# A decoder layer on one Trainium2 core: work moved across three stage borders, and GpSimd's first partition maximum called early

## The chip, the cores and the metric

The kernel runs on one core of a Trainium2 chip. The metric is device time in microseconds (us) of one execution. Below, PE is the matrix engine, DVE the vector engine, ACT the scalar engine, POOL is GpSimd, and SP the engine that issues the DMA transfers; each runs its own list of instructions in order and waits on semaphores.

## The reference

One decoder layer on x of 32 batches x 256 tokens x 256 features: windowed self-attention, cross-attention to 120 context rows, and a quantised feed-forward network, each behind a layer norm and with its residual added. The change touches the seams of the feed-forward part:

```python
def _L0_ffn_ref(x, w_gate, w_up, w_down):
    def act_qdq(x):
        qmax = 2.0 ** (ACT_BITS - 1) - 1.0
        scale = jnp.maximum(jnp.max(jnp.abs(x)) / qmax, 1e-12)
        return jnp.clip(jnp.round(x / scale), -qmax - 1.0, qmax) * scale
    ...
    x = act_qdq(x)
    up = act_qdq(x @ lpbq_dequant(w_up).T)
    gate = act_qdq(x @ lpbq_dequant(w_gate).T)
    sig = fixed_qdq_u16(jax.nn.sigmoid(gate))
    gate = act_qdq(gate * sig)
    o = act_qdq(gate * up)
    return o @ lpbq_dequant(w_down).T
```

Each `act_qdq` takes the largest absolute value of a whole tensor before anything can be scaled. That is why the feed-forward part falls into stages: at each border all engines wait for one maximum over the free axis (DVE), one over the 128 partitions (POOL), and a short chain that turns it into a scale (DVE).

## The kernel before

**Blocks.** The program is a row of blocks. At the end of a block every engine drains, POOL counts the others in and releases all of them. The blocks are: preparation; attention (a software pipeline over the 32 batches); the gate and up stage; the product maximum (the "F" stage); and the down projection.

**Tokens.** The feed-forward part works on NG = 16 groups of 512 tokens. A group's product (`products`) is 3 pairs of PSUM banks, 12 matmuls of 512 columns each, 36 in all; the 8 banks make 4 pairs, so PE can be 4 pairs ahead of whoever empties them (`free_of`).

**Gate and up block.** ACT rounds a group of the normalised input (`split`), DVE makes its low half (`low`), SP stores both halves (`store_x`), PE multiplies by the gate weights for q = 0..15, ACT copies the result out of PSUM (`copy`), DVE takes two maxima of it (`gate_maxima`), and SP stores the later groups (`store_raw`). Then comes the scale of the gate and the "top gate step": DVE and ACT work out the gate's largest product from its top value (`TOP`, `TSIG` on the statistics tile) and set the flag `needed`, which every engine reads (`when_needed`) before it goes on. For q = 16..31 PE multiplies by the up weights, its operands read back by `load_x` into 4 buffers (XBUFS); ACT and DVE meanwhile quantise the gate and its sigmoid.

**F block.** PE computes the up products of 12 groups again (`REDONE`, q = 32..43), ACT scales them to 16 bits (L1538), and DVE multiplies and takes the maximum (L1553), twice per group. Four spilled groups come back by DMA instead (L1508, L1532).

**Down block.** Per group DVE makes the product in two halves (`product`, L1634), ACT the high part (L1622), DVE the low part (`low`, L1642), PE 72 matmuls of 256 columns into 4 banks (`body`, L1675 to L1677), and DVE adds the residual (`add`, L1651).

The end of the gate half of the block reads, on ACT and on SP:

```python
for c in range(3):
    copy(NG, c)
act.wait_ge(main.s_all, 3)
act.activation(st(TOP), st(ALL), ACT.Identity, bias=magic[:, 0:1], scale=st(C_G)).then_inc(s_tg, 1)
...
for q in range(NG, NG + XBUFS):
    load_x(q)
```

Of the kernel before, what the change touches and what calls it, by code (L numbers as in the profile page):

```python
# [18 lines left out]
F32 = mybir.dt.float32  # L19
# [11 lines left out]
P = 128  # L31
# [102 lines left out]
def decoder_kernel(nc, x, ctx_in, mask, w_self, b_self, w_cross, b_cross, w_gate, w_up, w_down, out):  # L134
# [15 lines left out]
    with top:  # L150
# [43 lines left out]
        shift = sb("shift", [P, 1], F32, att)  # L194
        s_wload = sem("weights_loaded")
# [245 lines left out]
        with nc.Block() as block:  # L441
# [543 lines left out]
            def _(pool):  # L985
# [41 lines left out]
                pipeline(pool, body)  # L1027

# [47 lines left out]
        XBUFS = 4  # L1076

# [61 lines left out]


        with ExitStack() as c1:
# [55 lines left out]
            with nc.Block() as block:  # L1197

                @block.sync
                def _(sp):  # L1200
# [42 lines left out]
                    for q in range(NG, NG + XBUFS):  # L1243
                        load_x(q)
# [23 lines left out]
                @block.tensor  # L1268
                def _(pe):
                    for r in range(4):  # L1270
                        pe.wait_ge(s_xl, r + 1)
                        products(pe, r, r, 1, lambda c: free_of(pe, 3 * r + c - 4) if 3 * r + c >= 4 else None)
                    with pe.Fori(1, NG // 4, 1) as p:
                        for r in range(4):
                            pe.wait_ge(s_xl, p * 4 + (r + 1))
                            products(pe, r, r, 1, lambda c: pe.wait_ge(s_copy, p * 12 + (3 * r + c - 3)))
                    for q in range(NG, 2 * NG):
                        pe.wait_ge(s_xld[q % XBUFS], 16 * ((q - NG) // XBUFS + 1))
                        products(pe, q, q % XBUFS, 0, lambda c: free_of(pe, 3 * q + c - 4))

                @block.scalar
                def _(act):
# [55 lines left out]
                    for c in range(3):  # L1338
                        copy(NG, c)
# [3 lines left out]
                    act.activation(st(TSIG), st(TOP), ACT.Sigmoid, scale=st(S_G)).then_inc(s_tg, 1)  # L1343
                    with when_needed(act):
# [138 lines left out]
        with ExitStack() as c2:  # L1483
# [10 lines left out]
            with nc.Block() as block:  # L1494
# [20 lines left out]
                @block.tensor  # L1515
                def _(pe):
                    for q in range(2 * NG, 2 * NG + len(REDONE)):
                        pe.wait_ge(s_xld[q % XBUFS], 16 * ((q - NG) // XBUFS + 1))
                        products(pe, q, q % XBUFS, 0, lambda c: free_of(pe, 3 * q + c - 4))
# [44 lines left out]
        with ExitStack() as c3:  # L1564
# [17 lines left out]
            with nc.Block() as block:  # L1582
# [42 lines left out]
                def _(dve):  # L1625
# [29 lines left out]
                    for n in range(NG + 1):  # L1655
                        if n < NG:
                            product(n, 0)
                            product(n, 1)
                            low(n, 0)
                            low(n, 1)  # L1660
# [4 lines left out]
                def _(pe):  # L1665
# [14 lines left out]
                    for n in range(2):  # L1680
                        body(n, n, True)
# [32 lines left out]
```

## Time and profile before

| what | value |
|---|---|
| median of 3 runs | 1829.22 us (1828.81 to 1834.48) |
| the profiled execution, its own time | 1832.92 us |
| its span, first to last instruction | 1831.1 us |
| mean granted PE clock | 0.955 of full |
| PE / DVE / ACT / POOL busy | 86% / 88% / 65% / 50% of the span |
| attention block, about | 78 to 1279 us |
| gate and up block | 1279 to 1571 us |
| F block | 1571 to 1692.5 us |
| down block | 1692.5 to 1831 us |

A row of the timeline gives the start, the duration, engine and line, the operation with the tiles that it writes and reads, and in brackets the idle time of that engine just before and what ended it. A busy share is an average, and the feed-forward stages have different limits, so each border has to be read by itself. The clock column of a stretch is the share of full speed (2.4 GHz) that PE was granted; 0.50 is 1.2 GHz.

### The profile page before, as it was taken

The numbers are of one execution on the slowest core, as the hardware profiler recorded it, in microseconds if no ns is written. First come the engines' busy times: TensorE is split into PE (matmuls) and PEld (weight loads), VectorE is DVE, ScalarE is ACT, GpSimd is POOL, SyncE is SP. The second block draws the span as 40 slices with busy tenths as digits, with TensorE's granted clock in tenths as the row PEclk, the third lists the DMA queues.
The fourth block names the chain that finished last, engine by engine and source line by source line (L and its number), as shares of the span: only waits on it lengthen the run. The fifth ranks groups of instructions, "written<-read, shape, count | busy, mean of one in ns | idle before, by whom it ended". The sixth has DMA issues, their size and how long they took to land. (4 is left out here: it accounts for less than half of the span.)

```text
span 1831.1 us, 51868 instructions
## 1 busy us (share of the span) xinstructions
PE 1580.2 (86%) x20148; PEld 1223.0 (67%) x20148; DVE 1607.5 (88%) x2767; ACT 1194.9 (65%) x2041; POOL 917.6 (50%) x891
## 2 busy tenths in 40 slices
PE   0179999999999999999999999985899999686899
PEld 0157888888888888888888888863344344332788
DVE  5658999999999999999999999974699699799887
ACT  0046778787777777777777777764565699543332
POOL 5025877787787777878778777874000000000000
PEclk9789999999999999999999999986899999898899
DMA  3034443434344343444444434321347537462465
GB/s 100 12 98 114 128 123 109 133 113 122 109 128 127 106 134 116 118 118 122 131 111 128 122 110 121 103 84 51 142 177 302 214 135 265 180 219 79 166 228 180
DMA packets 226025, 246.20 MB, mean 134 GB/s; under 512 B 51696, under 2 KB 184064, under 8 KB 225792
## 3 DMA queue, kind: packets, MB, share of 16 engines
q1 hardware_dynamic: 225792, 243.02, 42.0%
q8 instruction: 154, 2.52, 0.6%
q14 instruction: 79, 0.65, 0.1%
HBM read 137.11 MB, written 99.35 MB: 129 GB/s over the span
## 5 line engine op out<-in xcount | busy, mean ns | idle before, releaser
L1012 POOL TENSOR_TENSOR self_p_lo<-self_p,self_p_hi 128x512 f16<-128x512 f32 x256 | 297.1, 1161 | 112.0 <-ACT self_p L738 111.8
L998 POOL TENSOR_TENSOR cross_u<-cross_y,cross_mx 128x480 f32<-128x480 f32 x256 | 252.9, 988 | 136.0 <-DVE cross_mx L865 135.0
L1012 POOL TENSOR_TENSOR cross_p_lo<-cross_p,cross_p_hi 120x512 f16<-120x512 f32 x256 | 297.1, 1161 | 6.0 <-ACT cross_p L738 6.0
L1135 PE MATMUL banks<-x_hl,w_gu_t 128*128 128x512 f16 x528 | 204.1, 387 | 46.2 <-PEq L1197 15.3
L1065 POOL PARTITION_ALL_REDUCE stats<-stats x5 | 1.8, 357 | 416.3 <-DVE stats L1058 403.1
L736 ACT ACTIVATE self_p_hi<-banks 128x512 f16<-128x512 f32 x256 | 152.3, 595 | 84.6 <-PE banks L606 84.5
L1136 PE MATMUL banks<-x_hl,w_gu_t 128*128 128x512 f16 x528 | 204.4, 387 | 0.0
L1137 PE MATMUL banks<-x_hl,w_gu_t 128*128 128x512 f16 x528 | 204.0, 386 | 0.0
L736 ACT ACTIVATE cross_p_hi<-banks,shift 120x512 f16<-120x512 f32 x256 | 179.2, 700 | 15.2 <-PE banks L606 14.7
L851 DVE SCALAR_TENSOR_TENSOR self_u<-banks,self_mx 128x512 f32<-128x512 f32 x256 | 177.0, 691 | 8.8
L846 DVE TENSOR_REDUCE self_mx<-banks 128x4 f32<-128x512 f32 x256 | 174.3, 681 | 10.1 <-PE banks L572 9.5
L738 ACT ACTIVATE cross_p<-banks,shift 120x512 f32<-120x512 f32 x256 | 181.2, 708 | 0.0
L865 DVE TENSOR_REDUCE cross_mx<-cross_y 128x4 f32<-128x480 f32 x256 | 167.2, 653 | 8.8
L858 DVE SCALAR_TENSOR_TENSOR cross_y<-banks,mask_c 128x480 f32<-128x480 f32 x256 | 165.6, 647 | 5.5 <-PE banks L590 5.5
L606 PE MATMUL banks<-ident,cross_u 128*120 128x128 f32 x1024 | 157.6, 277 | 7.3 <-ACT cross_p L738 5.0
L606 PE MATMUL banks<-ident,self_u 128*128 128x128 f32 x1024 | 154.6, 273 | 1.2 <-ACT self_p L738 1.2
L738 ACT ACTIVATE self_p<-banks 128x512 f32<-128x512 f32 x256 | 154.2, 602 | 0.0
L567 PE MATMUL banks<-mask_b,ident_b 128*64 128x512 bf16 x512 | 104.7, 406 | 50.2 <-DVE self_u L851 44.4
L1135 PEld LDWEIGHTS banks<-x_hl,w_gu_t 128*128 128x128 f16 x528 | 52.5, 99 | 115.3 <-issue 20.3
L606 PEld LDWEIGHTS banks<-ident,cross_u 128*120 128x120 f32 x1024 | 120.4, 140 | 9.5 <-POOL cross_u L998 6.8
L1675 PE MATMUL banks<-w_down_t,x_hl 128*128 128x256 f16 x384 | 105.8, 276 | 23.1 <-DVE o_lo L1642 23.1
L635 PE MATMUL banks<-v,self_p_hi 128*64 128x17 f16 x2048 | 119.8, 177 | 4.2 <-DVE self_o L883 1.0
(212 smaller groups left out, 5239.3 us busy)
## 6 DMA issues: line engine op xcount, KB each, us to landing
q_stack<-q_scratch SPq DMA_DIRECT2D x192, 128.0 KB, 2.7
q_scratch<-q_t SPq DMA_DIRECT2D x64, 256.0 KB, 2.7
x_scratch<-x SPq DMA_DIRECT2D x64, 256.0 KB, 2.1
x_hl<-x_parts_scratch SPq DMA_DIRECT2D x28, 512.0 KB, 5.0
k_blk<-k_scratch SPq DMA_DIRECT2D x192, 64.0 KB, 2.7
raw_gate_scratch<-stage SPq DMA_DIRECT2D x16, 768.0 KB, 3.3
slot_in<-raw_gate_scratch SPq DMA_DIRECT2D x16, 768.0 KB, 4.2
up_scratch<-f_up SPq DMA_DIRECT2D x12, 768.0 KB, 4.1
```

Source lines behind the costliest of these rows:

```text
L606: last = pe.transpose(att_.t_bank[0:n, q * P:(q + 1) * P], att_.u[:, kk % 2, q * n:(q + 1) * n], ident[:, :])
L736: act.activation(att_.p_hi[0:n, kk % 4, :], att_.t_bank[0:n, :], ACT.Exp, bias=bias, scale=scale).then_inc(att_.s_hi, 1)
L738: act.activation(att_.p32[0:n, kk % 2, :], att_.t_bank[0:n, :], ACT.Exp, bias=bias, scale=scale).then_inc(att_.s_p32, 1)
L846: dve.tensor_reduce(out=A.mx[:, r, :], in_=s3, axis=AX.X, op=ALU.max).then_inc(A.s_max, 1)
L851: dve.scalar_tensor_tensor(out=A.u[:, r, :].rearrange("p (h n) -> p h n", h=HU), in0=s3, scalar=SHIFT / LOGIT, in1=wide(A.mx[:, r, :], P), ...
L858: dve.scalar_tensor_tensor(out=y3, in0=C.s_bank[:, 0:HU * CTX].rearrange("p (h n) -> p h n", h=HU), scalar=LOGIT, in1=mask_c[:, t2, :].uns ...
L865: dve.tensor_reduce(out=C.mx[:, r2, :], in_=y3, axis=AX.X, op=ALU.max).then_inc(C.s_max, 1)
L998: pool.tensor_tensor(C.u[:, r, :].rearrange("p (h n) -> p h n", h=HU), C.y[:, r, :].rearrange("p (h n) -> p h n", h=HU), C.mx[:, r, :].uns ...
L1012: pool.tensor_tensor(att_.p_lo[0:n, kk % 4, :], att_.p32[0:n, kk % 2, :], att_.p_hi[0:n, kk % 4, :], ALU.subtract).then_inc(att_.s_lo, 1)
L1135: pe.matmul(bank, w_gu_t[:, k, 0, cols], hi, start=k == 0, stop=False)
L1136: pe.matmul(bank, w_gu_t[:, k, 0, cols], lo, start=False, stop=False)
L1137: last = pe.matmul(bank, w_gu_t[:, k, 1, cols], hi, start=False, stop=k == NC - 1)
```

## The change

Five edits, all at block or stage borders; no arithmetic on the data changes and no matmul is added.

1. **POOL** calls the maximum over partitions once at the end of the attention block, on a constant column (`half`) into a new 4-byte column (`largest`) that nothing reads.
2. **SP** issues three of the four operand loads for the up products inside the last three rounds of the gate loop, each behind that round's stores (EARLY = 3).
3. **ACT** does the top gate step ahead of the three copies of group 16.
4. **PE** does the first of the repeated products (q = 32) at the end of the gate and up block instead of at the start of the F block.
5. **Down block, first group:** DVE makes the first half's low part before the second half's product, and PE starts on the first half (m = 0..2 for all four banks) as soon as that is there.

```diff
@@ attention block, POOL
                 pipeline(pool, body)
+                pool.partition_all_reduce(largest[:, :], half[:, 0:1], P, RMAX)
@@ helper
+        def repeated(pe, q):
+            pe.wait_ge(s_xld[q % XBUFS], 16 * ((q - NG) // XBUFS + 1))
+            products(pe, q, q % XBUFS, 0, lambda c: free_of(pe, 3 * q + c - 4))
@@ gate and up block, SP
                         if g >= NG // 2:
                             store_raw(g, 0)
                             store_raw(g, 1)
-                    for q in range(NG, NG + XBUFS):
+                        if g >= NG - EARLY:
+                            load_x(g + EARLY)
+                    for q in range(NG + EARLY, NG + XBUFS):
                         load_x(q)
@@ gate and up block, PE
                         products(pe, q, q % XBUFS, 0, lambda c: free_of(pe, 3 * q + c - 4))
+                    repeated(pe, 2 * NG)
@@ gate and up block, ACT
-                    for c in range(3):
-                        copy(NG, c)
                     act.wait_ge(main.s_all, 3)
                     act.activation(st(TOP), st(ALL), ACT.Identity, bias=magic[:, 0:1], scale=st(C_G)).then_inc(s_tg, 1)
                     act.wait_ge(s_tg, 2)
                     act.activation(st(TSIG), st(TOP), ACT.Sigmoid, scale=st(S_G)).then_inc(s_tg, 1)
+                    for c in range(3):
+                        copy(NG, c)
@@ F block, PE
-                    for q in range(2 * NG, 2 * NG + len(REDONE)):
-                        pe.wait_ge(s_xld[q % XBUFS], 16 * ((q - NG) // XBUFS + 1))
-                        products(pe, q, q % XBUFS, 0, lambda c: free_of(pe, 3 * q + c - 4))
+                    for q in range(2 * NG + 1, 2 * NG + len(REDONE)):
+                        repeated(pe, q)
@@ down block, DVE
                             product(n, 0)
+                            if n == 0:
+                                low(n, 0)
                             product(n, 1)
-                            low(n, 0)
+                            if n > 0:
+                                low(n, 0)
                             low(n, 1)
@@ down block, PE
-                    for n in range(2):
-                        body(n, n, True)
+                    for h in range(2):
+                        pe.wait_ge(s_olo, h + 1)
+                        for t in range(GT):
+                            bank = banks[t][:, 0:D]
+                            for m in range(PM * h, PM * (h + 1)):
+                                ...
+                            if h == 1:
+                                last.then_inc(s_down, 1)
+                    body(1, 1, True)
```

How the instructions stand on ACT where the gate half ends, before; the tile `stage` takes the copies out of PSUM, `stats` holds the scales, and `needed` is the flag:

```order
L1303 ACTIVATE stage<-banks 128x1024 [waits raw_pair_done,gate_piece_maxima_ready,raw_stored_0]
L1303 ACTIVATE stage<-banks 128x1024 [waits raw_pair_done] x2
L1341 ACTIVATE stats<-stats,magic 128x1 [waits maximum_over_partitions_ready]
L1343 ACT_TABLE_LOAD
L1343 ACTIVATE stats<-stats 128x1 [waits top_gate_steps]
L1194 TENSOR_LOAD needed [waits gate_pass_flag_ready]
```

The same place on ACT in the changed program, whose lines are numbered a little higher:

```order
L1349 ACTIVATE stats<-stats,magic 128x1 [waits maximum_over_partitions_ready]
L1351 ACT_TABLE_LOAD
L1351 ACTIVATE stats<-stats 128x1 [waits top_gate_steps]
L1313 ACTIVATE stage<-banks 128x1024 [waits raw_pair_done,gate_piece_maxima_ready,raw_stored_0]
L1313 ACTIVATE stage<-banks 128x1024 [waits raw_pair_done] x2
L1201 TENSOR_LOAD needed [waits gate_pass_flag_ready]
```

The three copies of group 16 have moved from ahead of the two small steps to behind them; the read of the flag is still last.

On SP, the last three rounds of the gate loop before; `x_hl` are the operand buffers, `x_parts_scratch` and `raw_gate_scratch` lie in HBM:

```order
L1210 DMA x_parts_scratch<-x_hl 128x2048 [waits x_lo_ready]
L1224 DMA raw_gate_scratch<-stage 128x1536 [waits raw_pair_copied] x2
L1218 DMA x_hl<-x_parts_scratch 128x2048 [waits raw_pair_done,x_parts_stored_0]
L1218 DMA x_hl<-x_parts_scratch 128x2048 [waits raw_pair_done,x_parts_stored_1]
L1218 DMA x_hl<-x_parts_scratch 128x2048 [waits raw_pair_done,x_parts_stored_2]
L1218 DMA x_hl<-x_parts_scratch 128x2048 [waits raw_pair_done,x_parts_stored_3]
```

The same stretch of SP in the changed program:

```order
L1231 DMA raw_gate_scratch<-stage 128x1536 [waits raw_pair_copied] x2
L1225 DMA x_hl<-x_parts_scratch 128x2048 [waits raw_pair_done,x_parts_stored_0]
L1217 DMA x_parts_scratch<-x_hl 128x2048 [waits x_lo_ready]
L1231 DMA raw_gate_scratch<-stage 128x1536 [waits raw_pair_copied] x2
L1225 DMA x_hl<-x_parts_scratch 128x2048 [waits raw_pair_done,x_parts_stored_1]
L1217 DMA x_parts_scratch<-x_hl 128x2048 [waits x_lo_ready]
L1231 DMA raw_gate_scratch<-stage 128x1536 [waits raw_pair_copied] x2
L1225 DMA x_hl<-x_parts_scratch 128x2048 [waits raw_pair_done,x_parts_stored_2]
L1225 DMA x_hl<-x_parts_scratch 128x2048 [waits raw_pair_done,x_parts_stored_3]
```

The loads into buffers 0, 1 and 2 now stand one behind each round's raw stores, instead of all behind the last one.

On POOL, the end of the attention block and what follows, before; the row without a tile is the switch of POOL's configuration that the partition maximum needs:

```order
L988 TENSOR_TENSOR ln_rstd<-ln_var_plus_eps,half 128x2 [waits ln3_statistics_steps]
L441 UNCONDITIONAL_BRANCH
L1372 UNCONDITIONAL_BRANCH [waits barrier_Pool_Activation_PE_DVE_SP_gather]
L1065 ISA
L1065 ISA stats<-stats 128x1 [waits maximum_over_free_axis_ready] x3
```

The same place on POOL in the changed program:

```order
L989 TENSOR_TENSOR ln_rstd<-ln_var_plus_eps,half 128x2 [waits ln3_statistics_steps]
L1029 ISA
L1029 ISA largest<-half 128x1
L442 UNCONDITIONAL_BRANCH
L1382 UNCONDITIONAL_BRANCH [waits barrier_Pool_Activation_PE_DVE_SP_gather]
L1067 ISA stats<-stats 128x1 [waits maximum_over_free_axis_ready] x3
```

The switch and one call now stand ahead of the block's end, and the first call that counts has no switch in front of it.

## Rows read from the trace of the kernel before

**Rows 1.** Busy time by stretch: gate, up, F, down; then clock, DMA share, GB/s.

```profile
1310.00:1400.00 90.00, 90.00 (x419) 40.79 (x417) 85.02 (x59) 59.32 (x59) 0.00 (x0) 1.00 0.57 210
1476.00:1555.00 79.00, 79.00 (x366) 35.27 (x365) 78.65 (x61) 76.18 (x52) 0.00 (x0) 1.00 0.59 206
1582.00:1690.00 108.00, 87.59 (x389) 38.54 (x387) 104.33 (x63) 46.62 (x41) 0.00 (x0) 0.92 0.46 170
1704.00:1827.00 123.00, 123.00 (x1129) 110.16 (x1126) 101.36 (x120) 41.53 (x28) 0.00 (x0) 1.00 0.59 201
```

**Rows 2.** Timeline, all engines, from the attention block's end to the first rounding.

```profile
1272.53 0.69 POOL L988 TENSOR_TENSOR ln_rstd<-ln_var_plus_eps,half 128x2 f32<-128x2 f32 x1 [9.50 <-DVE ln_minus_mean L901]
...
1279.29 0.88 SPq L1204 DMA_DIRECT2D slot_in<-h_scratch  x2
...
1279.58 0.19 DVE L1058 TENSOR_REDUCE stats<-h_max 128x1 f32<-128x32 f32 x1
1286.40 0.38 POOL L1065 PARTITION_ALL_REDUCE stats<-stats  x1 [13.18 <-issue]
...
1287.58 1.15 ACT L1287 ACTIVATE sigmoid<-slot_in,stats 128x1024 int16<-128x1024 f32 x1 [10.80 <-DVE stats L1053]
```

**Rows 3.** Line L1065 (POOL, whole run), then L1204's first load: time to landing.

```profile
L1065 POOLq MODIFY_POOL_CONFIG  x2: 11/11/11, 1279.3 to 1279.3; - x2
...
DMA to landing us min/median/max: 4.6/4.6/4.6
```

**Rows 4.** Timeline from the gate half's end to the up half's start.

```profile
1423.46 0.61 PE L1135 MATMUL banks<-x_hl,w_gu_t 128*128 128x512 f16 x1 [6.62 <-DMA x_hl<-x_parts_scratch]
1424.03 0.35 POOL L1065 PARTITION_ALL_REDUCE stats<-stats  x1 [1.08 <-DVE stats L1058]
...
1434.21 0.38 ACT L1341 ACTIVATE stats<-stats,magic 128x1 f32<-128x1 f32 x1
...
1435.90 0.29 ACT L1343 ACTIVATE stats<-stats 128x1 f32<-128x1 f32 x1
...
1437.83 0.15 DVE L1448 TENSOR_SCALAR needed<-stats 128x1 int32<-128x1 f32 x1
...
1439.31 1.02 ACT L1303 ACTIVATE stage<-banks 128x1024 f32<-128x1024 f32 x1 [3.12 <-PE banks L1137]
```

**Rows 5.** Timeline across the border from the up half to the F block.

```profile
1555.35 0.38 PE L1137 MATMUL banks<-x_hl,w_gu_t 128*128 128x512 f16 x1
...
1559.54 2.35 DVE L1403 TENSOR_REDUCE up_max<-banks 128x1 f32<-128x1024 f32 x2
...
1568.71 1.82 DVE L1419 SCALAR_TENSOR_TENSOR kept_products<-gate,stats,sigmoid 128x1536 int16<-128x1536 int16 x1 [0.33 <-ACT sigmoid L1326]
...
1571.01 0.59 PE L1135 MATMUL banks<-x_hl,w_gu_t 128*128 128x512 f16 x1 [15.28 <-PEq L1197]
...
1575.26 1.11 ACT L1538 ACTIVATE f_up<-banks,stats 128x1024 int16<-128x1024 f32 x1 [6.65 <-PE banks L1137]
...
1581.59 3.36 DVE L1553 CUSTOM_DVE_ANT_0 f_o<-kept_products,f_up 128x3072 uint8<-128x3072 int16 x1 [11.05 <-ACT f_up L1538]
```

**Rows 6.** Timeline of the down block's start: DVE, ACT, PE.

```profile
1692.83 3.55 DVE L1634 SCALAR_TENSOR_TENSOR slot_in<-kept_products,stats,stage 128x1536 int16<-128x1536 int16 x2 [0.55 <-PEq L1494]
1694.68 1.48 ACT L1622 ACTIVATE x_hl<-slot_in 128x1536 f16<-128x1536 int16 x1 [17.69 <-DVE slot_in L1634]
...
1697.92 0.96 DVE L1642 TENSOR_TENSOR o_lo<-slot_in,x_hl 128x1536 f16<-128x1536 int16 x1 [0.68 <-ACT x_hl L1622]
...
1698.94 0.39 PE L1675 MATMUL banks<-w_down_t,x_hl 128*128 128x256 f16 x1 [23.11 <-DVE o_lo L1642]
```

**Rows 7.** Busy time by stretch, two restarts of PE after long idle; the clock stands third last.

```profile
1290.60:1294.00 3.40, 3.32 (x8) 1.19 (x9) 0.71 (x2) 1.31 (x2) 0.00 (x0) 0.50 0.96 306
1698.90:1703.60 4.70, 4.66 (x22) 3.22 (x23) 4.31 (x3) 2.71 (x2) 0.00 (x0) 0.50 0.00 0
```

**Rows 8.** Timeline of PE in the up half: its one wait for a bank.

```profile
1470.67 0.39 PE L1135 MATMUL banks<-x_hl,w_gu_t 128*128 128x512 f16 x1 [3.47 <-DVE up_max L1403]
```

More of the change, by code:

```diff
@@ L194, in decoder_kernel @@
         shift = sb("shift", [P, 1], F32, att)
+        largest = sb("largest", [P, 1], F32, att)
         s_wload = sem("weights_loaded")
@@ L1076, in decoder_kernel @@
         XBUFS = 4
+        EARLY = 3
         ffn = top.enter_context(ExitStack())
@@ L1678, in body @@
                             last.then_inc(s_down, 1)
-                    for n in range(2):
-                        body(n, n, True)
+                    for h in range(2):
[3 more added lines that the diff above has]
+                            for m in range(PM * h, PM * (h + 1)):
+                                hi = o_hi[:, 0, m * GRP + t * P:m * GRP + (t + 1) * P]
+                                lo = o_lo[:, 0, m * GRP + t * P:m * GRP + (t + 1) * P]
+                                pe.matmul(bank, hi, w_down_t[:, m, 0, :], start=m == 0, stop=False)
+                                pe.matmul(bank, lo, w_down_t[:, m, 0, :], start=False, stop=False)
+                                last = pe.matmul(bank, hi, w_down_t[:, m, 1, :], start=False, stop=m == NM - 1)
+                            if h == 1:
+                                last.then_inc(s_down, 1)
+                    body(1, 1, True)
                     with pe.Fori(1, NG // 2, 1) as q:
```

## The prediction, made before the changed kernel ran

> **What bounds the kernel now.** I read the busy time by stretch first, because the page's 86% for PE and 88% for DVE average over stages with different limits. In [rows 1] the gate stretch and the down stretch keep PE busy for the whole of their length (90.00 of 90.00 and 123.00 of 123.00 us at full clock): PE sets the pace there. In the F stretch it is DVE (104.33 of 108.00). In the up stretch DVE (78.65 of 79.00) leads, with PE level only because it is held back by banks. So a stage's end moves with the engine that paces it, and what can be saved lies at the borders, where that engine waits. Then I read the timeline at each border and looked for the wait that ends last.
>
> Border A, attention to gate [rows 2]: DVE hands its maximum to POOL at 1279.77 (1279.58 + 0.19), POOL starts only at 1286.40, with 13.18 us of idle time that nothing in the profile explains, and ACT's first rounding starts at 1287.58. Border B, gate to up [rows 4]: POOL has the second maximum at 1424.38 (1424.03 + 0.35), but ACT's small step stands behind three copies and starts at 1434.21; the flag is written at 1437.83 and the up half starts with ACT's copy at 1439.31. PE itself waited 6.62 us for operands, until 1423.46. Border C, up to F [rows 5]: PE ends the up products at 1555.7, idles 15.28 us until the block's border, and DVE waits 11.05 us for the first recomputed group. Border D, F to down [rows 6]: PE waits for DVE's second low part until 1698.94.
>
> **The sum is made against the profiled execution: 1832.9 us of its own, 1831.1 of span.** The median of the three runs is 1829.2, 3.7 lower, and I subtract the same saving from it.
>
> **Term A, the early partition maximum: 2.1 us.** In [rows 3] POOL's configuration is switched at 1279.31, and the first maximum starts 7.1 us later, 6.6 us after its input was there; the later call of [rows 4] sat idle for 1.08 us only, and for DVE. So the first call costs 6.6 to 7.1 us once. Moved ahead, switch and call follow POOL's last work, which ends at 1273.22 [rows 2]: the load ends at 1279.8 to 1280.3, the call 0.38 later, at 1280.2 to 1280.7. That is past the old border: the block now waits for POOL. A border costs 0.48 us (DVE's last end 1570.53 to PE's 1571.01 in [rows 5]), so SP issues the input loads at 1280.7 to 1281.2 instead of 1279.29. These become what ends last: the first lands 4.6 us after its issue [rows 3], at 1285.3 to 1285.8, while the scale is ready by about 1283 (0.29 us from load to DVE, 0.64 for the maximum, then the 0.8 from 1286.78 to 1287.58). ACT starts 1.8 to 2.3 us earlier; I take 2.1, not the 6.6 that leave the chain. PE paces the gate half, so its start carries through. Bounds: 3.7 if the border does not wait for POOL (1287.58 against 1279.29 + 4.6), 0.9 if PE's clock, 0.50 at its restart [rows 7], rises at the same moment as before, so that half of the lead is lost.
>
> Here the Trainium skill has a price: GPSIMD Engine Reference, section 2.1, says that the first call to a freshly loaded kernel pays about 6 us (5.95 measured) that no instruction in a profile shows. The rows agree in kind, with 6.6 to 7.1; by the page's figure the border would come at 1280.0, term A would be 2.9 and the time 1807.3.
>
> **Term B, ACT's step ahead of the copies and the early loads: 9.8 us.** The step needs POOL's maximum, at 1424.38, and the gate's scale, which DVE writes before it. It then starts at 1424.42 in place of 1434.21, 9.79 earlier, and everything from there to the flag is a chain of the same small instructions: flag at 1428.0, up half at 1429.5. That holds only if the three copies fit in between, and this is what the loads are for. They are issued one per round behind the raw stores, so group 16's operands are there when PE ends group 15 at about 1416.9, instead of 6.6 us later; PE goes on at full clock, 48 matmuls for 4 pairs at 0.215 us [rows 1] end at 1427.2. ACT's second step ends at 1426.4 (1435.90 + 0.29 less 9.79), and its copies follow to about 1429.2 with nothing to wait for. Behind the loads on SP stand the next round's stores; a load's own waits (PE done with the group four back, that buffer stored) are met a round earlier, so they are held for an issue of about half a microsecond. DMA was 0.57 busy in this half [rows 1]. The cover ends with the stage's start; what follows moves along. Bounds: 9.8 above; 8.8 if ACT reads the flag only after its third copy (1429.2 against 1428.2).
>
> **Term C, q = 32 ahead of the border: 7.6 us.** PE is free from 1555.7. Its three pairs need DVE's maxima of the pairs four back; the latest of the three is the first of the two that start at 1559.54 [rows 5], so it is done by about 1563.6, ahead of DVE's last requantisation (1570.53): the border is not delayed. ACT then scales at once, 3 x 1.0 from 1570.9, and DVE starts at 1574.0 instead of 1581.59. The stage stays DVE's. Next in line is the first spilled group, whose load waits behind the fourth recomputed group: PE now does three groups in the block before it instead of four, 7.75 us less (36 x 0.215), so that wait moves along too. Bounds: 7.6 and, with PE's restart at half clock lasting as long as the longer one in [rows 7], 6.9.
>
> **Term D, the down block's start by halves: 1.6 us.** By [rows 6]: first product ends 1694.64, high part 1696.16, low part now at once, 1697.15; PE starts at 1697.2, 1.7 earlier. The price is on DVE: the second product waits behind the low part, which waits 1.5 us for ACT, so group 1's second low part ends at 1707.4 (two products of 1.74 start to start, 1.48, 0.96). PE's group 0, 22 matmuls at half clock in 4.70 [rows 7] and 50 at 0.109 [rows 1], ends at 1707.35: just covered. Before, group 1 started at 1698.94 + 10.15 = 1709.1. From there PE is continuous; DVE was busy 101.36 of 123.00. Bounds: 1.7, and 0.9 with the clock rising at the old moment.
>
> Sum: 2.1 + 9.8 + 7.6 + 1.6 = 21.1. 1832.9 - 21.1 = 1811.8 for that execution, **1829.2 - 21.1 = 1808.1 for the median**. Bounds together: 17.5 to 22.8, so 1806.4 to 1811.7.
>
> **Rivals.**
> - *Border A gives nothing*: the later border and a slow first load eat it. For it: the load must take 6.3 us instead of 4.6. 19.0 saved, 1810.2. Chance 0.08.
> - *The early call does not spare the later one* (the switch or its load is paid again after the border). Against it: the built program has one switch only. Then A is a loss of 1.5, the time 1811.7. Chance 0.04.
> - *Operands come no earlier* because SP is held up among the stores. PE then starts group 16 at 1423.46, 8 matmuls in 3.4 us and 40 at 0.215, its fourth pair is done at 1435.5, and B is 3.8: 1814.1. Chance 0.05.
> - *F takes it back*: DVE's later waits (3.7 us idle in [rows 1]) grow by what it starts earlier: 1815.7. Against it: the load chain moves by 7.75. Chance 0.05.
> - *Slower: PE falls to half clock in the up half.* PE starts that half without its old lead, and it needs 7.75 us a group where DVE needs about 7.85 (78.65 us for ten groups). [Rows 8] shows one wait for a bank, 3.47 us; a spell at half clock as in [rows 7] loses 1.7 us of matmuls. TensorE: Matmul & The Clock Gate, "A second HAM failure mode", says that PE idling between groups for cycling PSUM banks lets the clock swing and costs throughput; that speaks against a change that lets PE catch up with the banks. But PE waits only when 4 pairs, 10.3 us of work, lie finished ahead. To end over 0.3% slower, PE would have to lose 21.1 + 5.5 us beyond that lead and the up half's slack, some 16 spells or more in 16 groups: 1834.7. Chance 0.02.
>
> 0.3% (5.5 us, the width of the three runs) is about what a measurement of this kernel can tell from no change.
>
> **How the numbers follow.** The forecast holds 0.74, the rivals 0.24, and 0.02 is for several terms failing together into no change. All cases but the last rival and that one are faster by more than 0.3% (under 1823.7): faster 0.96, same 0.02, slower 0.02. The range takes the bounds, 1806.4 to 1811.7, and reaches to the first three rivals on the slow side and to the scatter of a median on the fast side: 1804.5 to 1814.
>
> **What would show it.** A: POOL's early call ending at 1280.2 to 1280.7, the first load issued about 1281, ACT's first rounding ended by a DMA and not by DVE. B: no PE idle at the gate's end, ACT's small step directly behind POOL's second maximum. C: DVE's first F instruction some 3.5 us after the border. D: PE's second group without a gap. Wrong would be: a load in F or A that grows, PE at half clock in the up half, or POOL holding the border past 1282.

## The result, and the profile of the changed kernel

The changed kernel was measured in three jobs, each against the kernel before on the same chip:

| job | before, median (runs) | changed, median (runs) | ratio, 95% interval |
|---|---|---|---|
| first, the one forecast | 1831.97 us (5) | 1816.57 us (5) | 0.9919 [0.9901, 0.9938] |
| second (`again`) | 1832.26 us (23) | 1812.20 us (5) | 0.9882 [0.9862, 0.9901] |
| third (`again_2`) | 1830.82 us (11) | 1810.91 us (6) | 0.9877 [0.9853, 0.9901] |

It is faster by 15.4 us in the first job, and by 20.1 and 19.9 in the others. The forecast was 1808.1, with a range to 1814.0 and a saving of 21.1; the first job's time lies 8.5 us above it.

The first profile of the changed kernel (own time 1816.29, span 1814.5, granted clock 0.957; PE 87%, DVE 89%, ACT 66%, POOL 51% busy) against that of before, stretch by stretch; each stretch runs from the row above to its own, and the stretches add up to the span.

| stretch ends with | before, us | changed, us | difference | predicted |
|---|---|---|---|---|
| end of DVE's last input maximum (attention) | 1277.50 | 1282.90 | +5.40 | 0 |
| ACT's first rounding | 10.08 | 6.70 | -3.38 | A: -2.1 |
| PE's second gate group | 12.56 | 13.66 | +1.10 | in A |
| DVE's first up maximum | 139.39 | 129.60 | -9.79 | B: -9.8 |
| DVE's last requantisation of the block | 131.01 | 131.03 | 0 | 0 |
| DVE's first F instruction | 11.05 | 3.47 | -7.58 | C: -7.6 |
| end of DVE's last F instruction | 108.86 | 107.85 | -1.01 | 0 |
| DVE's first product of the down block | 2.38 | 2.38 | 0 | 0 |
| the span's end | 138.30 | 136.92 | -1.38 | D: -1.6 |

So behind the attention block 22.0 us were saved in this pair of profiles, where 21.1 had been forecast, and the attention block, in which only POOL's last instruction is new, took 5.4 back. That the two figures lie so close is in part luck: the F block of this profile of before was long, and against the second one (`before_again`, in the table below) the same stretch saves 19.1.

Timeline of the changed kernel at border A, which answers to [rows 2]:

```profile
1277.93 0.69 POOL L989 TENSOR_TENSOR ln_rstd<-ln_var_plus_eps,half 128x2 f32<-128x2 f32 x1 [9.50 <-DVE ln_minus_mean L902]
...
1282.21 0.69 DVE L956 TENSOR_REDUCE h_max<-banks 128x1 f32<-128x512 f32 x1 [4.36 <-ACT h_t L799]
1284.27 0.38 POOL L1029 PARTITION_ALL_REDUCE largest<-half  x1 [5.65 <-issue]
1284.94 6.19 SPq L1211 DMA_DIRECT2D slot_in<-h_scratch  x3
...
1285.52 0.35 POOL L1067 PARTITION_ALL_REDUCE stats<-stats  x1 [0.87 <-DVE stats L1060]
...
1289.60 1.15 ACT L1297 ACTIVATE sigmoid<-slot_in,stats 128x1024 int16<-128x1024 f32 x1 [7.42 <-DMA slot_in<-h_scratch]
```

The unexplained wait now stands ahead of the constant's maximum and is 5.65 us long; the maximum that counts waits 0.87 for DVE only. ACT's rounding is ended by a DMA and no longer by DVE, 4.66 us after the load's issue, as forecast.

Borders B, C and D of the changed kernel, from its timeline, answering to [rows 4 to 6]:

```profile
1427.14 0.35 POOL L1067 PARTITION_ALL_REDUCE stats<-stats  x1 [1.09 <-DVE stats L1060]
1427.52 0.39 ACT L1349 ACTIVATE stats<-stats,magic 128x1 f32<-128x1 f32 x1 [6.49 <-POOL stats L1067]
1429.22 0.29 ACT L1351 ACTIVATE stats<-stats 128x1 f32<-128x1 f32 x1
1429.42 2.83 ACT L1313 ACTIVATE stage<-banks 128x1024 f32<-128x1024 f32 x3
1431.16 0.15 DVE L1458 TENSOR_SCALAR needed<-stats 128x1 int32<-128x1 f32 x1
1432.85 2.35 DVE L1413 TENSOR_REDUCE up_max<-stage 128x1 f32<-128x1024 f32 x2 [1.54 <-ACT stage L1313]
...
1562.06 1.82 DVE L1429 SCALAR_TENSOR_TENSOR kept_products<-gate,stats,sigmoid 128x1536 int16<-128x1536 int16 x1 [0.33 <-ACT sigmoid L1336]
1567.35 3.36 DVE L1562 CUSTOM_DVE_ANT_0 f_o<-kept_products,f_up 128x3072 uint8<-128x3072 int16 x1 [3.47 <-ACT f_up L1547]
...
1677.58 1.82 DVE L1643 SCALAR_TENSOR_TENSOR slot_in<-kept_products,stats,stage 128x1536 int16<-128x1536 int16 x1 [0.55 <-PEq L1504]
1680.95 0.96 DVE L1651 TENSOR_TENSOR o_lo<-slot_in,x_hl 128x1536 f16<-128x1536 int16 x1 [1.55 <-ACT x_hl L1631]
1681.96 0.40 PE L1699 MATMUL banks<-w_down_t,x_hl 128*128 128x256 f16 x1 [23.07 <-DVE o_lo L1651]
```

ACT's small step starts 0.03 us behind POOL's second maximum, the three copies follow without a wait, and the flag comes 3.67 behind that maximum (13.45 in [rows 4]). DVE's first F instruction waits 3.47 us where it waited 11.05 [rows 5]. PE starts the down block 4.38 us behind DVE's first product, 6.11 in [rows 6].

Busy time by stretch, changed kernel; the first four answer to [rows 1], the last three are restarts of PE (the clock stands third last):

```profile
1312.00:1402.00 90.00, 90.00 (x419) 40.79 (x417) 85.12 (x59) 58.40 (x59) 0.00 (x0) 1.00 0.57 210
1469.00:1548.00 79.00, 79.00 (x364) 34.68 (x363) 78.65 (x61) 76.16 (x52) 0.00 (x0) 1.00 0.59 206
1568.00:1675.00 107.00, 85.58 (x388) 37.97 (x386) 104.34 (x63) 46.35 (x41) 0.00 (x0) 0.93 0.45 167
1688.00:1810.00 122.00, 122.00 (x1120) 109.36 (x1119) 103.59 (x122) 44.41 (x30) 0.00 (x0) 1.00 0.60 202
1292.70:1296.30 3.60, 3.60 (x9) 1.33 (x10) 0.69 (x1) 1.23 (x2) 0.00 (x0) 0.50 0.96 306
1682.00:1686.70 4.70, 4.70 (x23) 3.33 (x24) 3.15 (x3) 1.48 (x1) 0.00 (x0) 0.50 0.01 3
1602.20:1605.40 3.20, 2.81 (x7) 1.04 (x8) 3.20 (x3) 2.35 (x3) 0.00 (x0) 0.50 0.95 297
```

Each stage's pace is as before, and in this stretch of the up half PE was granted full clock throughout.

### The profile page after: what moved, and what is told of

The parts are those of the page before. It is cut to its first block and busy times, and to the rows that moved or that the text cites. A ratio compares the mean times of both kernels' runs of the same rounds, so it can differ in the third digit from the quotient of the medians.

```text
span 1814.5 us, 51869 instructions
## 1 busy us (share of the span) xinstructions
PE 1581.8 (87%) x20148; PEld 1225.3 (68%) x20148; DVE 1608.6 (89%) x2767; ACT 1193.6 (66%) x2041; POOL 917.3 (51%) x892
## 5 line engine op out<-in xcount | busy, mean ns | idle before, releaser
L847 DVE TENSOR_REDUCE self_mx<-banks 128x4 f32<-128x512 f32 x256 | 174.5, 682 | 10.4 <-PE banks L573 9.8
L607 PEld LDWEIGHTS banks<-ident,self_u 128*128 128x128 f32 x1024 | 120.4, 142 | 2.9 <-issue 1.4
L638 PE MATMUL banks<-v,self_p_lo 128*64 128x17 f16 x2048 | 120.8, 177 | 0.0
```

What stands on the lines that cost most here:

```text
L607: last = pe.transpose(att_.t_bank[0:n, q * P:(q + 1) * P], att_.u[:, kk % 2, q * n:(q + 1) * n], ident[:, :])
L847: dve.tensor_reduce(out=A.mx[:, r, :], in_=s3, axis=AX.X, op=ALU.max).then_inc(A.s_max, 1)
```

## Experiments

Two theories for the missing microseconds: CHANCE, the attention block's length moves by itself, with the places where PE is granted 0.50; and CALL, the early partition maximum lengthens that block. A third question came up on the way: whether the F block gives part of term C back. The table holds what each profile showed, in us: the attention block's end; its tail, from the end of DVE's fourth last input maximum to that of the last; from there to PE's second gate group; the F block from DVE's first to last instruction; and the stretch behind the attention block (span less its end).

| kernel | median (runs) | ratio, 95% | attention end | tail | second gate group | F | behind |
|---|---|---|---|---|---|---|---|
| before, profile of the forecast | | | 1277.5 | 61.6 | 22.6 | 108.9 | 553.6 |
| before_again | 1832.74 (12) | 1.0000 [0.9988, 1.0012] | 1277.6 | 61.6 | 22.6 | 106.4 | 550.7 |
| changed, first profile | 1816.57 (5) | 0.9919 [0.9901, 0.9938] | 1282.9 | 64.5 | 20.4 | 107.9 | 531.6 |
| again | 1812.20 (5) | 0.9882 [0.9862, 0.9901] | 1282.7 | 64.5 | 20.3 | 108.0 | 531.7 |
| again_2 | 1810.91 (6) | 0.9877 [0.9853, 0.9901] | 1282.1 | 64.4 | 20.6 | 107.8 | 531.7 |
| no_early_max | 1813.56 (6) | 0.9901 [0.9881, 0.9920] | 1277.2 | 61.6 | 22.6 | 108.9 | 534.6 |
| no_early_max_2 | 1816.11 (5) | 0.9903 [0.9875, 0.9930] | 1280.2 | 63.5 | 23.8 | 108.1 | 535.1 |
| early_max_only | 1827.74 (12) | 0.9976 [0.9965, 0.9988] | 1279.0 | 61.5 | 19.1 | 106.3 | 547.2 |
| early_max_only_2 | 1830.14 (12) | 0.9984 [0.9967, 1.0001] | 1274.1 | 62.1 | 19.3 | 106.7 | 547.6 |
| order_back | 1812.11 (5) | 0.9877 [0.9861, 0.9893] | 1281.8 | 62.3 | 19.3 | 109.4 | 533.1 |
| loads_back | 1816.08 (5) | 0.9896 [0.9880, 0.9912] | 1279.0 | 63.7 | 20.2 | 107.6 | 538.3 |
| repeat_back | 1819.76 (6) | 0.9915 [0.9900, 0.9930] | 1281.1 | 63.8 | 20.5 | 106.1 | 537.5 |
| repeat_back_2 | 1817.64 (6) | 0.9912 [0.9885, 0.9938] | 1283.2 | 64.5 | 20.3 | 106.4 | 538.2 |
| halves_back | 1812.85 (5) | 0.9877 [0.9858, 0.9896] | 1276.3 | 61.6 | 19.2 | 108.6 | 532.8 |
| busy_tail | 1808.51 (6) | 0.9863 [0.9839, 0.9888] | 1276.2 | 59.8 | 21.5 | 108.7 | 533.2 |
| busy_gate | 1809.82 (6) | 0.9878 [0.9853, 0.9903] | 1280.9 | 64.5 | 17.3 | 106.9 | 527.9 |
| busy_borders | 1806.88 (6) | 0.9856 [0.9829, 0.9883] | 1282.7 | 64.4 | 17.4 | 108.2 | 528.6 |
| busy_gate_tail | 1809.15 (5) | 0.9871 [0.9844, 0.9897] | 1276.4 | 59.8 | 18.5 | 109.3 | 530.9 |

### Both kernels again, and the early call by itself

`again`, `again_2` and `before_again` change nothing.

> The changed kernel, nothing altered. The two profiles so far differ by 16.6 us of span; read by stage, the borders and the F block gained 22.0 and the attention block, which holds no edited instruction but POOL's last one, ended 5.4 later (DVE's last input maximum ends at 1282.9 against 1277.5). Theory CHANCE: that 5.4 is where the granted clock happened to stand at 0.50 in the attention block's last 80 us; another execution draws anew. Then this profile's attention end lies anywhere between about 1277 and 1283, and the ratio to the kernel before tends to 22.0 us saved, 0.988, within the scatter of a few us. Theory CALL: POOL's early call, or its code, lengthens the attention block each time. Then the attention end is again at 1282 to 1283 and the ratio again 0.992.

> The kernel before, nothing altered. CHANCE: its attention end moves by some us against 1277.5, and the stretches at clock 0.50 in the last 80 us of that block lie elsewhere. CALL: attention end within 1 us of 1277.5. The ratio is 1.000 by both; how far it strays is the scatter of the method.

> The changed kernel once more, nothing altered. Its two jobs gave ratios of 0.9919 and 0.9882 to the kernel before, which CHANCE explains by the attention block: its end has lain between 1276.3 and 1282.9 in ten profiles, with and without the early call (1276.3 with it). CHANCE: ratio 0.988 to 0.990, what follows the attention block 531 to 533 us, attention end anywhere in 1276 to 1283.

`no_early_max` (run twice) takes the call out of the changed kernel, `early_max_only` (twice) puts it alone into the kernel before:

```diff
                 pipeline(pool, body)
-                pool.partition_all_reduce(largest[:, :], half[:, 0:1], P, RMAX)
```

> The changed kernel without POOL's early call. By the profiles the call is worth 2.3 us at the border (3.4 less 1.1 that PE's first group gave back at half clock). CHANCE: 2.3 us slower than the changed kernel in the same job, ratio to before about 0.989 if the changed one shows 0.988; POOL's first call waits 6.6 us for its kernel again. CALL: the attention block is short again (ends 1277 to 1278), so this kernel is 3.1 us faster than the changed one, 0.989 against 0.992.

> The kernel before with POOL's early call alone. CHANCE: 2.3 us faster, ratio 0.9988, attention end anywhere in 1277 to 1283, and from that end to ACT's first rounding 6.7 us instead of 10.1. CALL: attention end at 1282 to 1283 and the time 3.1 us longer than before, ratio 1.0017.

> The changed kernel without POOL's early call, a second time. CHANCE: the attention end moves away from the 1277.2 of its first profile as readily as with the call, anywhere in 1276 to 1283, and the median lies 2 to 3 us above the changed kernel's 1811 to 1816. CALL: attention end again 1277 to 1278 as in all three profiles without the call so far, and the median no higher than the changed kernel's.

> The kernel before with the early call alone, a second time (first: ratio 0.9976, attention end 1279.0). CHANCE: ratio 0.997 to 0.999 again (2.3 to 3.5 us from the border), attention end anywhere in 1276 to 1283. CALL: attention end at 1281 to 1283 and a ratio of 1.000 to 1.002.

CALL, which has the block longer each time, falls, though not every run came as CHANCE had it. With the call alone the median was 4.5 us below the kernel before in `early_max_only` and 3.5 below in `early_max_only_2` (whose interval just reaches 1), and the attention block ended at 1279.0 and 1274.1, the second the earliest of all; without the call it ended at 1277.2 and, the second time, at 1280.2. On the other side `before_again` ended it at 1277.6 and `again` at 1282.7, both where CALL put them, and `no_early_max` was 1.4 us slower than `again` where 2.3 had been expected.

The call's own worth stands in the column of the second gate group, if profiles with a like tail are compared. Where the tail took 61.5 to 62.3 us (mean clock 0.77), that column is 22.6 three times without the call and 19.1 to 19.3 four times with it; where the tail took 63.5 to 64.5 (0.69 to 0.72), it is 23.8 once without and 20.2 to 20.6 six times with it. Term A is 3.4 in both. The plain means, 22.9 and 19.9, give 3.0 because they mix the two kinds. What parts the kinds is PE's first gate group, 9.5 to 9.6 us behind a short tail and 10.4 to 10.7 behind a long one; so the +1.10 in the first table comes with the tail and not with the call. Busy time over the first group, of the kernel before and then of `early_max_only`, both with short tails (the changed kernel's, behind a long one, is 1292.70:1303.20 further below):

```profile
1290.70:1300.15 9.45, 9.45 (x37) 3.94 (x38) 1.59 (x2) 5.24 (x6) 0.00 (x0) 0.82 0.74 255
```

```profile
1288.55:1298.10 9.55, 9.52 (x36) 3.98 (x37) 1.56 (x2) 5.29 (x6) 0.00 (x0) 0.81 0.74 254
```

The three profiles of the changed kernel all ended the block at 1282.1 to 1282.9. Each execution's time and mean clock tell that this is not so every time: in `again` and `again_2` the traced execution was the slowest of its job, at 1816.21 and 1815.68 us and clock 0.957, while seven of the eleven executions had 0.960 to 0.964 and took 1806.4 to 1812.2. Long tails (63.5 or more) are commoner with the call, eight of the twelve profiles without extra matmuls in the tail, against one of four without it; that is too few to tell from chance.

### The parts undone one by one

`order_back`: ACT's copies ahead of the step again, early loads kept. `loads_back`: all four loads behind the last round again.

```diff
+                    for c in range(3):
+                        copy(NG, c)
                     act.wait_ge(main.s_all, 3)
...
-                    for c in range(3):
-                        copy(NG, c)
```

```diff
-                        if g >= NG - EARLY:
-                            load_x(g + EARLY)
-                    for q in range(NG + EARLY, NG + XBUFS):
+                    for q in range(NG, NG + XBUFS):
```

> The changed kernel, but ACT's three copies of group 16 stand ahead of the top gate step again; the early loads stay. Read by what follows the attention block (last input maximum to the span's end), which the two profiles of the changed kernel put at 531.6 and 531.7 us. LOADS (the early operands carry term B): PE ends the third pair of group 16 about 1 us after POOL's second maximum, so the step starts some 1 to 1.5 us later and the stretch is 532.7 to 533.2. ORDER (the place of the step carries it): the step is late by most of the old 9.8, the stretch 537 or more. Attention end: CHANCE, anywhere in 1277 to 1283; CALL, at 1282 to 1283.

> The changed kernel, but SP issues all four operand loads behind the last round's stores again; the step stays ahead of the copies. LOADS: PE idles some 6.6 us at the gate's end, its fourth pair is done some 6 us later, the up half has no lead to start on, and the stretch behind the attention block is about 537.7. ORDER: the step alone gives the flag at the same place as in the changed kernel and the up half follows; the stretch is within 1 us of 531.7.

LOADS holds. With the old order DVE's first up maximum came 130.77 us behind the second gate group instead of 129.60, so the order is worth 1.2 once the operands are early. With the late loads it came at 129.70, but the up half then took 129.29 us instead of 122.38: the start was early, and the matmuls were missing behind it. Waits of ACT in `loads_back`, from the end of the gate half to that of the up half (us in total, times, longest):

```profile
ACT stage L1311 <- PE banks L1140: 7.1, 4, 2.4
```

In the changed kernel ACT has no such wait in the same stretch. So the two halves of term B are not equal: undoing the loads costs 6.9 of the 9.8 and leaves the step 2.9, undoing the step's place costs 1.2 and leaves the loads 8.6.

`repeat_back` (twice) puts q = 32 back into the F block, `halves_back` undoes the down block's start (the reverse of the change's last two pieces).

```diff
-                    repeated(pe, 2 * NG)
...
-                    for q in range(2 * NG + 1, 2 * NG + len(REDONE)):
+                    for q in range(2 * NG, 2 * NG + len(REDONE)):
```

> The changed kernel, but PE does q = 32 at the start of the F block again. STAGE: DVE's first F instruction comes 11.1 us after the border instead of 3.5, and DVE's two waits for spilled groups are what they were before (3.7 us in one profile of before, 2.3 in another, against 2.8 in the changed one), so the stretch behind the attention block is 538.5 to 540.5. Rival, COVERED: the F block takes some of it back because the first spilled group waits less when DVE is later; then 536 or less.

> The changed kernel with the down block's first group as before. STAGE: PE starts 1.7 us later behind DVE's first product (6.1 instead of 4.4), and by the second group 1.4 of it remain; the stretch behind the attention block is 533.0 to 533.4. Rival, CLOCK: the clock rises at the same moment either way, so that the earlier start was spent at 0.50 and no more than 0.9 remains: 532.6 or less.

> The changed kernel with q = 32 back at the start of the F block, a second time (first: the F block's DVE chain 106.1 us from its first instruction's start to its last one's end, against 107.8 to 109.4 in five profiles with q = 32 ahead of the border). TAKEN BACK (DVE's earlier start makes it wait longer for the second spilled group): 106.1 to 106.5 again, and the stretch behind the attention block 537 to 538, so that the edit is worth 5.5 to 6.2 and not 7.6. Rival, SCATTER (the waits for spilled groups vary by 2 to 3 us in either version): 107.5 or more, and the stretch 539 or more.

Neither STAGE nor COVERED fits `repeat_back`: 537.5 and 538.2 lie between them. DVE's first F instruction came 11.3 and 11.4 us after the border instead of 3.47, but the F block itself took 106.1 and 106.4, as TAKEN BACK said for the second run. Without q = 32 ahead of the border F took 106.1 to 106.7 in five profiles of six (108.9 in the profile of the forecast), with it 107.6 to 109.4 in eight without extra matmuls; means 106.8 and 108.3, so 1.5 of term C's 7.6 go back. Most of it lies in DVE's wait for the second spilled group: 0 to 0.13 us in those five, 0.8 to 2.0 in the eight. PE's restart behind its wait for a bank is where they part; first of the changed kernel, then of `repeat_back`, with the stretch behind it:

```profile
1602.59 0.61 PE L1138 MATMUL banks<-x_hl,w_gu_t 128*128 128x512 f16 x1 [2.61 <-ACT f_up L1547]
```

```profile
1608.42 0.39 PE L1138 MATMUL banks<-x_hl,w_gu_t 128*128 128x512 f16 x1 [2.42 <-ACT f_up L1546]
```

```profile
1608.50:1611.60 3.10, 3.10 (x15) 1.39 (x16) 3.10 (x3) 1.87 (x2) 0.00 (x0) 1.00 1.00 313
```

A matmul of 0.61 us is one at clock 0.50 (the changed kernel's 1602.20:1605.40 above), one of 0.39 is at full clock. In the 18 profiles the second wait is 0.13 or less in the six where PE stays at full clock behind that restart, and 0.79 or more in the twelve where it is granted 0.50 there, from the first matmul on or, in five of them, from 0.2 to 1.1 us behind it. The profile of the forecast is one of those five, and `busy_gate`, with q = 32 ahead of the border, is one of the six. That is a match, not a test: no run changed this restart alone, so that its clock is the way by which F takes the 1.5 back is likely and not shown.

`halves_back` reads best in its last stretch, DVE's first product to the span's end: 138.6 against 136.9, so term D is 1.7 here, and 1.1 by the means of the four profiles of kernels before the edit (137.9) and the nine with it (136.8). The stretch behind the attention block, 532.8, lies between STAGE and CLOCK and tells less, since F strays by more than the term.

### PE kept busy where its clock falls

`busy_tail` gives PE 4 matmuls of 256 columns twice in each of the attention block's last 31 units. `busy_gate` gives it 18 of 512 columns at the gate's start; `busy_borders` adds the same kind at the other two restarts; `busy_gate_tail` is the first two together. Nothing reads what these matmuls write.

```diff
+                def busy(it, k):
+                    if it.i * UNITS + k > BATCH * UNITS:
+                        for _ in range(4):
+                            pe.matmul(A.s_bank[:, 0:D], w16[:, SQ, 0, 0, 0:P], w16[:, SQ, 0, 0, :], start=True, stop=True)
...
+                        busy(it, k)
                         weighted_values(C, it, k)
...
+                        busy(it, k)
                         transposes(C, it, k)
@@ busy_gate: helper; gate and up block, PE
+        def busy(pe, bank, n):
+            for _ in range(n):
+                pe.matmul(psum[:, bank, :], w_down_t[:, 0, 0, 0:P], w_down_t[:, 0, :, :].rearrange("p h d -> p (h d)"),
+                          start=True, stop=True)
...
+                    busy(pe, 7, 18)
                     for r in range(4):
```

> The changed kernel with PE given 4 extra matmuls of 256 columns, into a bank that nobody uses any more, ahead of the cross scores' weighted values and ahead of the transposes in the attention block's last 31 units. From the fourth last input maximum to the last one, ten profiles took 61.5 to 64.5 us, with several stretches at clock 0.50 in it. CLOCK (PE at 0.50 makes that tail long, and where the stretches fall makes it vary): the stretches at 0.50 go or get fewer, and the tail takes 60 us or less. Rival, FILL: PE is not what the tail waits for, or the extra matmuls hold its own steps up: 64.5 or more.

> The changed kernel with 18 extra matmuls of 512 columns on PE (into bank 7, from weights that are there already) while it waits for the first gate operands. CLOCK: PE does the first gate group at full clock, 7.8 us instead of 9.5 to 10.7, so from the last input maximum's end to the second group's start it takes 17.6 us instead of 19.2 to 20.5, and the stretch behind the attention block is 529 to 530. Rival, LATE: the extra matmuls are still running, or the clock falls all the same, when the operands come: no gain, 531.5 or more.

> The same 18, and extra matmuls at the other two restarts: 28 behind q = 32 ahead of the F border, 40 at the end of the F block behind DVE's 29th maximum, and 10 at the start of the down block. CLOCK: the gate's 2.3 us as in the run with those 18 alone; in the F block DVE's two waits shrink from 2.8 us together towards 1 because PE's second group there is no longer half as fast; and in the down block the second group starts 12.3 us after DVE's first product instead of 14.8. The stretch behind the attention block is 525 to 526.5, the ratio about 0.985. LATE: 531 or more.

> The changed kernel with both kinds of extra matmuls that helped: 18 at the gate's start and those in the attention block's last 31 units. CLOCK: attention tail 60 us or less, from the attention block's end to the second gate group 17.3 us or so, the stretch behind the attention block 528 to 530.5, the ratio about 0.985, some 4 us below the changed kernel in the same days' runs. Rival, LATE: with PE busy to the attention block's end the clock at the gate's start was good already, so the second kind adds under 1 us to the first and the ratio stays at 0.9865.

Busy time over the attention block's tail: the kernel before, the changed one, and `busy_tail`.

```profile
1215.90:1277.60 61.70, 39.37 (x413) 30.39 (x410) 35.08 (x78) 31.42 (x59) 34.72 (x35) 0.77 0.17 55
```

```profile
1218.40:1282.95 64.55, 42.85 (x413) 33.04 (x411) 35.05 (x78) 31.39 (x59) 34.64 (x35) 0.69 0.16 52
```

```profile
1216.40:1276.30 59.90, 54.09 (x614) 45.09 (x613) 35.00 (x78) 31.13 (x58) 34.83 (x35) 0.97 0.18 57
```

DVE, ACT and POOL do the same work in the same time, and PE the same 413 matmuls, in 3.5 us more of busy time where the mean clock is 0.69 and not 0.77; the tail is 2.9 longer. With 201 matmuls more the clock is 0.97 and the tail 59.8, the shortest, twice over. So CLOCK holds for the tail: PE at half clock makes it long. Of what comes ahead of the tail, where the fourth last maximum ended at 1212.0 to 1219.5, this tests nothing.

At the gate's start the first group, in `busy_gate` and in the changed kernel:

```profile
1290.40:1298.20 7.80, 7.78 (x36) 3.54 (x37) 1.58 (x2) 5.29 (x6) 0.00 (x0) 1.00 0.94 314
```

```profile
1292.70:1303.20 10.50, 10.50 (x36) 4.24 (x37) 1.77 (x2) 5.26 (x6) 0.00 (x0) 0.73 0.65 226
```

The same 36 matmuls at full clock save 2.7, as expected; the stretch behind the attention block, 527.9, lies below CLOCK's 529 because F was short as well (106.9). In `busy_borders` that stretch is 528.6, between CLOCK and LATE, and the gate's start gave all of it. The down block gave nothing: 136.6 us from DVE's first product to the end against 136.9, where 2.5 had been expected, because DVE's second low part and not PE sets the second group there (the prediction's "just covered"):

```profile
1689.36 0.28 PE L1698 MATMUL banks<-w_down_t,x_hl 128*128 128x256 f16 x1 [0.50 <-DVE o_lo L1662]
```

F gave nothing either (108.2): its restart behind the bank was at 0.50 again. And in `busy_tail` a shorter tail left POOL's first call uncovered: it ended 2.4 us behind the last input maximum instead of 1.7, which is 0.7 of the 1.1 by which the second gate group came later behind it.

Against `again_2` in the same job, `busy_borders` is 4.0 us lower in the median, `busy_tail` 2.4 and `busy_gate` 1.1; the intervals overlap, so no version is shown to beat the changed kernel. The pair in `busy_gate_tail` added nothing that could be measured: LATE's 0.9865 and CLOCK's 0.985 both lie in its interval, its second gate group came after 18.5 us and not 17.3, and 530.9 is just above CLOCK's 530.5.

## Why the prediction was right and where it failed

**The mechanisms came true.** Border A: the load ends ACT's wait, POOL no longer does. B: 9.79 of 9.8. C: 7.58 of 7.6 at the border. D: 1.1 to 1.7 for 1.6. The slower rival did not come: the up half takes the same 131.0 us and runs at full clock. "Operands come no earlier" and "the early call does not spare the later one" did not come either.

**The step that failed is "1829.2 - 21.1 = 1808.1 for the median".** It went wrong in two places. It took the median of three runs as the level of the kernel before, though the profiled execution itself took 1832.9; five jobs put that level at 1830.8 to 1834.3, and the first job's 1831.97 accounts for 2.8 of the 8.5 us. And it put the attention block at nothing: the sum has no term for it, and the range, 1804.5 to 1814, let the stages' bounds vary but not this block. The other 5.7 us of the 8.5 are a saving of 15.4 in place of 21.1. In the two traced executions the stages behind the block saved 22.0, and the block itself ended 5.4 later than in the profile that the forecast was made from, so that 16.6 were left; 2.9 of the 5.4 lie in the tail, where the clock was 0.69 and not 0.77, and 2.5 ahead of it, which no run tested. In 18 profiles its end lay between 1274.1 and 1283.2, and the executions of the kernel before lay 8 to 14 us apart within a job of 11 or more.

The first job's five runs had 1816.57 for a median, 4.4 to 5.7 above the same kernel's later ones. Their mean clock goes with that: 0.956 to 0.957 in all five (1813.8 to 1818.9 us), as in the four slowest of the eleven later executions (0.957 to 0.958, 1813.1 to 1816.2). Why all five fell low in one job stays open, and for the four without a trace so does the stage in which they lost the time.

**Terms that were mis-sized.** A: 2.1 forecast, 3.4 measured. The forecast let POOL's call end 7.0 to 7.5 us behind its last work and hold the border; the call did hold it, but ended 6.0 behind that work (1277.93 + 0.69 to 1284.65), and the load went out 0.3 behind the call instead of 0.48. The Trainium skill's GPSIMD Engine Reference, section 2.1, gives about 6 us for the first call to a freshly loaded kernel. The trace agrees, with 5.65 us idle ahead of the call; the forecast's estimate by that figure, 2.9 for term A, came nearer than its sum. C: of 7.6, F gives 1.5 back by the means. The forecast's sentence "that wait moves along too" holds for the first spilled group, whose load is issued 23.7 us behind DVE's first F instruction in `repeat_back` and 23.8 in the changed kernel; it did not see the second group, and the rival "F takes it back", with a chance of 0.05 and 7.6 us, came true by a fifth. By these figures the sum is 3.4 + 9.8 + 6.1 + 1.1 = 20.4, against 20.1 and 19.9 measured in the second and third job, where the attention block's scatter is in the measured ones too.

## What to carry to other kernels

Sum a change against the profiled execution, but subtract the sum from a level that many runs give: three runs put it 2.8 us low here. A stage that an edit doesn't touch still moves the result, so a range needs its scatter as well as the terms' bounds. Undo the parts one at a time and read the stage that each part touches: from the second gate group to the first up maximum twelve profiles agree at 129.6 us, so that 1 us can be told there, where the whole time needs 5. And compare like with like: a stage that comes behind the noisy one can carry its mark, as the first gate group did.

## What the runs showed of the hardware that was not expected

The same instructions of the attention block's tail took 61.5 to 64.5 us by the mean clock that PE was granted, 0.77 to 0.69, and 59.8 at 0.97, with other engines' work unchanged. PE's first group behind the border went with it: 9.5 to 9.6 us where the tail's clock was 0.77, 10.4 to 10.7 where it was 0.69 to 0.72, in all 14 profiles without extra matmuls. In the F block one restart of PE was granted 0.50 in some executions and full clock in others of kernels with the same F code, and DVE's wait behind it was 0.79 to 2.3 us or next to nothing.
